# Rounded gelu values transposed by DMAs instead of TensorE, and the transpose of the key maxima moved in TensorE's order

### What is the reference?

```python
def activation_quant(x):
    scale = 127.0 / jnp.clip(jnp.max(jnp.abs(x), axis=-1, keepdims=True), EPS_Q)
    return jnp.clip(jnp.round(x * scale), -128, 127) / scale
def weight_quant(w):
    return jnp.sign(w) * jnp.mean(jnp.abs(w))
def bit_linear(x, w, b, dim_in):
    x_q = activation_quant(simple_rms_norm(x, dim_in))
    return jnp.einsum('bsd,od->bso', x_q, weight_quant(w)) + b
def _L0_ffn_ref(x, w1, b1, w2, b2):
    h = jax.nn.gelu(bit_linear(x, w1, b1, DIM), approximate=False)   # 512 -> 2048
    return bit_linear(h, w2, b2, INNER)                              # 2048 -> 512
x = x + jnp.tanh(g_xattn[0]) * _L0_xattn_ref(_layernorm(x), ctx_2048, ctx_2048)
x = x + jnp.tanh(g_ffn[0]) * _L0_ffn_ref(_layernorm(x), w1, b1, w2, b2)
```

### Which lines change?

The turning of h_int on TensorE and its copies on ScalarE and VectorE are taken out. SyncE issues one transposing DMA for each half tile, four a step, ahead of the first store. hT keeps the offset of 1536; one more matmul at the head of each `down`, of a tile filled with -1536 with the partition sums of w2's signs, takes it away. These sums are made once, in step 0, by 16 matmuls and one copy. The transpose that spreads the key maxima (`spread_k`) moves from between the two turnings to after the first product with v, and into another bank.

```diff
         def k_all_ps(n):
-            return ps_f[0][:, 0:P] if isinstance(n, int) and n <= 2 else ps_s[1][:, 1, CAUSAL:512]
+            if isinstance(n, int) and n < 3:
+                return ps_f[1][:, 0:P] if n < 2 else ps_s[1][:, 1, CAUSAL:512]
+            return ps_f[0][:, 0:P]
# SyncE
+            def move_h(f, t, half, last_step=False):
+                if half == 0 and (t == 0 or last_step):
+                    later(h_first_ready, f + t + 1)
+                elif last_step:
+                    later(h_int_ready, 3 * f + t + 1)
+                else:
+                    later(h_int_ready, 3 * f + 2 * t + half)
+                cols = slice(half * INNER // 2, (half + 1) * INNER // 2)
+                sp.dma_start_transpose(hT[t][:, 8 * half:8 * half + 8, :],
+                                       h_int[t][:, cols]).then_inc(h_moved[t][half], 16)
...
                 if not isinstance(n, int) or n >= 2:
+                    move_h(n - 2, 0, 0)
+                    move_h(n - 2, 0, 1)
+                    move_h(n - 2, 1, 0)
+                    move_h(n - 2, 1, 1)
                     store(n - 2, 0)
# ScalarE
                     exp(0)
-                    if ffn:
-                        turn_h(0, 0)
                     exp(1)
...
-                    if ffn:
-                        turn_h(1, 0)
...
-                    if ffn:
-                        turn_h(1, 1)
# TensorE
                 elif i == 0 and not (isinstance(n, int) and n == 0):
                     pe.wait_ge(max_ready, 2 * n - 1)
-                elif i == 1 and not (isinstance(n, int) and (n < 2 or n + 1 == B)):
-                    pe.wait_ge(k_top_ready, n + 2)
+                elif i == 1 and isinstance(n, int) and n == 1:
+                    pe.wait_ge(k_top_ready, 3)
...
+            def down(f, t, half, k_needed=0, last_step=False):
+                bank = ps_f[t if last_step else 0][:, :]
+                if half == 0:
+                    if t == 0 or last_step:
+                        pe.wait_ge(gelu_done, NT * NN * (f + 1))
+                    else:
+                        pe.wait_ge(down_kept, NT * f + 1 + CREDIT)
+                    if t == 0 and not last_step:
+                        pe.wait_ge(k_top_ready, k_needed)
+                    pe.matmul(bank, offset[:], w2_part[:], start=True, stop=False)
+                pe.wait_ge(h_moved[t][half], 16 * (f + 1))
+                for i in range(8 * half, 8 * half + 8):
+                    last = pe.matmul(bank, hT[t][:, i, :], w2_sign[:, i, :],
+                                     start=False, stop=i == NI - 1)
...
                     shifted(b, 0)
-                    if ffn:
-                        turn_h(f, 0, 0)
-                        if b.second:
-                            spread_k(n + 2)
-                        turn_h(f, 0, 1)
                     shifted(b, 1)
                     next_scores(0)
                     times_v(b, 0, prep)
+                    if ffn and b.second:
+                        pe.wait_ge(gelu_done, NT * NN * n)
+                        spread_k(n + 2)
                     shifted(b, 2)
...
-                    if ffn:
-                        turn_h(f, 1, 0)
                     shifted(b, 7)
...
                     times_v(b, 7, prep)
-                    if ffn:
-                        turn_h(f, 1, 1)
                     turn_back(b, 6)
# VectorE
                 if ffn:
-                    turn_h(f, attn)
                     largest_h(f, 1, 0)
```

More of the change, by code:

```diff
@@ L231, in build @@
         hT = [sb(f"hT{t}", [P, NI, P], F16) for t in range(NT)]
+        w2_part = sb("w2_part", [P, D], F16)
+        offset = sb("offset", [P, P], F16)
         y_out = [sb(f"y_out{t}", [P, D]) for t in range(NT)]
@@ L242, in build @@
         maxT_ps = ps_s[1][0:2 * H, 0, CAUSAL:512].bitcast(F16)
-        mag_ps = ps_f[0][:, 0:2]
+        mag_ps = ps_q[1][:, 1, 0:2]
         def k_all_ps(n):
-            return ps_f[0][:, 0:P] if isinstance(n, int) and n <= 2 else ps_s[1][:, 1, CAUSAL:512]
+            if isinstance(n, int) and n < 3:
+                return ps_f[1][:, 0:P] if n < 2 else ps_s[1][:, 1, CAUSAL:512]
+            return ps_f[0][:, 0:P]
         b1_part = [h_int[i][0:BIAS].bitcast(BF16) for i in range(2)]
@@ L323, in build @@
         h_int_ready = sem("h_int_ready")
-        h_turned = sem("h_turned")
-        hT_ready = sem("hT_ready")
+        w2_summed = sem("w2_summed")
+        w2_part_ready = sem("w2_part_ready")
+        h_moved = [[sem(f"h_moved{t}{half}") for half in range(2)] for t in range(NT)]
         down_ready = sem("down_ready")
@@ L443, in _ @@
             pipeline(sp, step, first=3)
+            for t in range(NT):
+                for half in range(2):
+                    move_h(B - 1, t, half, last_step=True)
             store(B - 1, 0)
@@ L470, in _ @@
             pool.memset(dq_partsT[:], 0.0).then_inc(bias_cleared, 1)
+            order.link(pool.memset(offset[:], -ROUND16))
             pool.memset(ones_f[:], 1.0).then_inc(consts_made, 1)
@@ L721, in keep_oT @@
                     act.activation(oT[p % 4][:], ps_q[p % 2][:, 0, :], ACT.Copy).then_inc(oT_ready, 1)
[L723 to L728, removed]
                 def keep_down(t):
@@ L780, in step @@
                     keep_oT(5)
-                    if ffn:
-                        turn_h(1, 0)
-                    else:
+                    if not ffn:
                         take_weights((6,))
@@ L786, in step @@
                     keep_oT(7)
-                    if ffn:
-                        turn_h(1, 1)
-                    else:
+                    if not ffn:
                         take_weights((7,))
+                        act.wait_ge(w2_summed, 1)
+                        act.activation(w2_part[:], ps_f[0][:, :], ACT.Copy).then_inc(w2_part_ready, 1)
                 else:
                     square(1, 1)
-                    turn_h(0, 0)
-                    turn_h(1, 0)
                 if ffn and attn:
@@ L902, in turn_back @@
                     elif not (isinstance(n, int) and n == 0):
-                        pe.wait_ge(hT_ready, 2 * (NT * (n - 1) + 1))
+                        pe.wait_ge(gelu_done, NT * NN * n)
                 for t in range(NT):
@@ L956, in turn_h @@
                         pe.wait_ge(gelu_done, NT * NN * (f + 1))
-                else:
-                    bank = ps_f[0][:, :]
-                    if half == 0:
+                    else:
                         pe.wait_ge(down_kept, NT * f + 1 + CREDIT)
[L961 to L977, removed]
-                    last.then_inc(down_ready, 1)
+                    if t == 0 and not last_step:
+                        pe.wait_ge(k_top_ready, k_needed)
@@ new lines, in down, with sum_w2 @@
+                    pe.matmul(bank, offset[:], w2_part[:], start=True, stop=False)
[3 more added lines that the diff above has]
+                                     start=False, stop=i == NI - 1)
+                if half == 1:
+                    last.then_inc(down_ready, 1)
+            def sum_w2(piece):
+                pe.wait_ge(w_signed, piece + 1)
+                for i in range(4 * (piece - 4), 4 * (piece - 3)):
+                    last = pe.matmul(ps_f[0][:, :], ident_h[:], w2_sign[:, i, :],
+                                     start=i == 0, stop=i == NI - 1, skip_group_check=True)
+                if piece == 7:
+                    last.then_inc(w2_summed, 1)
@@ L1022, in step @@
                     shifted(b, 0)
-                    if ffn:
-                        turn_h(f, 0, 0)
-                        if b.second:
-                            spread_k(n + 2)
-                        turn_h(f, 0, 1)
                     shifted(b, 1)
                     next_scores(0)
+                    if not ffn:
+                        sum_w2(4)
                     times_v(b, 0, prep)
+                    if ffn and b.second:
+                        pe.wait_ge(gelu_done, NT * NN * n)
+                        spread_k(n + 2)
                     shifted(b, 2)
@@ L1034, in step @@
                     if ffn:
-                        down(f, 0, range(8))
-                    next_scores(2)
+                        down(f, 0, 0, n + 3 if b.second else B)
                     if not ffn:
                         spread_k(n + 2)
+                    next_scores(2)
                     turn_back(b, 0)
@@ L1042, in step @@
                     if ffn:
-                        down(f, 0, range(8, NI))
+                        down(f, 0, 1)
                     turn_back(b, 1)
@@ L1047, in step @@
                     next_scores(4)
+                    if not ffn:
+                        sum_w2(5)
                     turn_back(b, 2)
@@ L1068, in step @@
                         scores(nxt, 9)
+                        sum_w2(6)
+                        sum_w2(7)
                         total_mag()
                     if ffn:
-                        down(f, 1)
```

(9 more changed lines are left out.)

### What does the profiler show before the change?

The page is one execution under the profiler, slowest core; times in us unless marked ns, Lnnn a source line. Parts: engine busy times, 40 slices in busy tenths (PEclk is TensorE's granted clock), DMA queues, the critical chain, the costliest instruction groups (busy, mean ns, idle before and its releaser), DMA issues.

```text
span 426.8 us, 7722 instructions
## 1 busy us (share of the span) xinstructions
PE 322.3 (76%) x2268; PEld 184.7 (43%) x2282; DVE 308.3 (72%) x713; ACT 250.6 (59%) x369; POOL 220.1 (52%) x395
## 2 busy tenths in 40 slices
PE   0235676679979798589878799679987997797776
PEld 0222344336634465245643465345633563354333
DVE  3998878977699668767689658976797477535442
ACT  2728457586547664567537564575647764865570
POOL 5300132544854575535754475655764576567561
PEclk9999999698999899989999699999999999999899
DMA  5999952520044202620045201530053101000001
GB/s 189 329 238 327 270 158 69 156 62 14 2 142 150 56 2 92 181 61 13 0 126 161 59 0 72 174 99 3 2 167 102 28 2 49 2 0 27 25 2 49
DMA packets 41808, 39.04 MB, mean 91 GB/s; under 512 B 4191, under 2 KB 32863, under 8 KB 41189
## 3 DMA queue, kind: packets, MB, share of 16 engines
q1 hardware_dynamic: 39086, 30.26, 24.8%
q10 hardware_dynamic: 2688, 8.39, 5.4%
HBM read 21.31 MB, written 4.19 MB: 60 GB/s over the span
## 4 chain that ended last, share of the span: by engine, by line
PE 24%; DVE 22%; POOL 19%; issue 15%; ACT 9%; SPq 4%; DMA 2%; POOLq 1%; ACTq 1%; DVEq 0%
PE ps_q L891 6%; POOL h_int L524 4%; POOL pT L571 4%; PE ps_f L975 4%; DVE neg_max L1190 4%; SPq L364 4%; ACT junk L700 3%; PE ps_f L937 3%; PE ps_s L872 2%; PE ps_f L966 2%; POOL lim_h L505 2%; PE ps_q L817 2%; DVE xn L1120 2%; POOL gain_h L499 2%; POOL inv_h L510 2%
## 5 line engine op out<-in xcount | busy, mean ns | idle before, releaser
L710 ACT ACTIVATE pT<-ps_s,exp_scale 128x768 f32<-128x768 f32 x64 | 57.6, 900 | 61.4 <-PE ps_s L873 61.3
L571 POOL TENSOR_SCALAR_AFFINE_SELECT pT<-pT 128x256 f32<-128x256 f32 x128 | 51.8, 428 | 64.2 <-ACT pT L710 61.6
L1190 DVE TENSOR_REDUCE neg_max<-ps_s 128x3 f32<-128x384 f32 x128 | 65.1, 551 | 16.7 <-PE ps_s L851 16.5
L937 PE MATMUL ps_f<-w_sign,yT 128*128 128x512 f16 x256 | 70.0, 398 | 6.2 <-ACT h L694 4.5
L975 PE MATMUL ps_f<-w_sign,hT 128*128 128x512 f16 x256 | 59.3, 379 | 5.8 <-ACT hT L726 4.7
L891 PE MATMUL ps_q<-pT,v_aug 128*64 128x256 f32 (+1 forms) x512 | 59.3, 355 | 3.9 <-POOL pT L571 3.7
L694 ACT ACTIVATE h<-ps_f,dq_y 128x512 f32<-128x512 f32 x64 | 42.4, 682 | 18.2 <-PE ps_f L941 17.9
L891 PEld LDWEIGHTS ps_q<-pT,v_aug 128*64 128x64 f32 x512 | 32.8, 143 | 27.6 <-issue 11.9
L1291 DVE TENSOR_REDUCE amax_h<-h 128x1 f32<-128x1024 f32 x32 | 38.2, 1211 | 8.4 <-ACT h L694 8.4
L846 PE MATMUL ps_s<-k_stack,q_stack 96*128 96x128 f16 x128 | 30.1, 235 | 14.4 <-DMA q_stack<-ql 7.8
L937 PEld LDWEIGHTS ps_f<-w_sign,yT 128*128 128x128 f16 x256 | 24.2, 102 | 35.9 <-ACT h L694 10.9
(11 more groups left out here) (131 smaller groups left out, 661.3 us busy)
## 6 DMA issues: line engine op xcount, KB each, us to landing
x_in<-in_x SPq DMA_DIRECT2D x8, 512.0 KB, 3.5
kT<-in_ctxT SPq DMA_DIRECT2D x8, 512.0 KB, 4.5
v_in<-in_ctx SPq DMA_DIRECT2D x8, 512.0 KB, 3.6
h<-in_w1T ACTq DMA_DIRECT2D x4, 1024.0 KB, 8.1
k_stack<-kh SPq DMA_DIRECT2D x64, 64.0 KB, 2.4
q_stack<-qh SPq DMA_DIRECT2D x64, 64.0 KB, 2.1
h<-in_w2T ACTq DMA_DIRECT2D x4, 1024.0 KB, 5.7
out_y<-y_out SPq DMA_DIRECT2D x16, 256.0 KB, 2.1
```

What stands on the lines that cost most here:

```text
L571: last = pool.affine_select(out=diag, in_=diag, pattern=[[0, 2], [1, P]], compare_op=ALU.is_ge, fill=0.0, base=0, channel_multiplier=-1)
L710: act.activation(pT[p % 4][:], ps_s[0][:, :, 0:CAUSAL], ACT.Exp, scale=exp_scale[b.par][:]).then_inc(exp_done, 1)
L937: pe.matmul(ps_f[k % 2][:, :], yT[:, c, t, :], w1_sign[:, c, cols], start=c == 0, stop=False)
L1190: dve.tensor_reduce(neg_max[:, :, ORDER[i]], score_bank(i)[:, 0:CAUSAL].rearrange("p (s k) -> p s k", k=P), AX.X, ALU.max, negate=True).th ...
```

### How fast was the old version?

| | |
|---|---|
| median of 3 runs | 431.06 us (427.05 to 439.77) |
| profiled execution, its own time | 428.56 us |
| its span in the profile | 426.8 us |
| PE (TensorE matmul) busy | 322.3 us, 76% |
| DVE (VectorE) busy | 308.3 us, 72% |
| ACT (ScalarE) busy | 250.6 us, 59% |
| POOL (GpSimd) busy | 220.1 us, 52% |
| chain of waits that ended last | PE 24%, DVE 22%, POOL 19%, issue 15%, ACT 9% |

### What was predicted before the run?

No engine was taken to bound the kernel, but a chain of waits through all in each step. Net 14 - 3 - 4 - 1 = 6 to 7 us gave 424 us, range 408 to 456 us.

### What happened to the run time?

Run time went up by 0.67%.

The changed kernel took 433.08 us (median of 20 runs, 429.65 to 439.9) where the kernel before took 430.77 us (20 runs, 426.71 to 439.77): a ratio of 1.0067, 95% interval 1.0038 to 1.0097. It is slower by 0.4 to 1.0%. Medians further down stand beside ratios of undisturbed runs alone, which is why the two do not always divide exactly.

A forecast was written before the change was run, and what follows sets the result against it.

The forecast's parts named there:

- Together about 2 us in each of seven steps, 14 us: Steps running attention and feed-forward: removing transposes and copies was to save about 2 us each, 14 us in all.
- 1 us of TensorE's wait at the turning: Between first and second score products: 1 us counted as gained from TensorE's 1.9 us wait for rounded values.
- 0.5 us of ScalarE's copy: On ScalarE behind the first exponential: removing the copy of transposed values was to gain 0.5 us a step.
- the last turning, 0.62 us: Last transposes of h_int, 0.62 us: said to delay attention's last transposes and the statistics opening the next step.
- Moving the key maxima delays VectorE about 1 us off the path: Moved transpose of the key maxima: was to delay VectorE about 1 us without lengthening the path.
- 4 to 5 us each, partly overlapped: Transposing DMAs replacing the TensorE transposes: estimated time of each, from store and load rows; hardly a loss expected.
- The strongest way to the other side: Transposing DMAs take 7 us or more and serialize: `down` ends 5 us late in seven steps, x load slips; 465 us.
- The last step's bare round trips cost some 4 us: Last step: the DMA round trips, not hidden behind other work, were to add some 4 us.
- The sums in step 0 about 1 us: Step 0: making the partition sums of w2's signs was to add about 1 us.
- 14 - 3 - 4 - 1: Whole kernel: 14 us saved, less 3 extra matmuls' time, 4 last round trips, 1 sums; net 6 to 7 us.

### Why was the prediction wrong?

The prediction was 424 us, 408 to 456 us, a gain of 7 us; measured were 433.08 against 430.77 us, ratio 1.0067 (1.0038 to 1.0097).

**The main cause of the outcome is TensorE's granted clock.** Without the turnings, TensorE did less in the stretch between a step's first two exponentials and was then granted half its clock (1.2 instead of 2.4 GHz) for longer: 34.1 us instead of 17.1 us between the first and fifth exponentials of seven steps, where it holds up attention. The same step of the same instructions (but for unread transposes at its end) took 46.06 us at full clock and 47.77 us with 6.8 us of half clock. With unread transposes put into two gaps of each step and nothing else altered, the median clock went from 0.925 to 0.971 and the changed kernel from 433.08 us (1.0067) to 425.55 us (0.9861, interval 0.9817 to 0.9904). A like filling (28 instead of 40 transposes a step) took the kernel before from a clock of 0.956 to 0.972 and left its time where it was, at 1.0001 (0.9948 to 1.0054). So the clock takes 2.1% from the changed kernel, which is 1.4% faster than the one before when the clock is kept up.

**The step that failed** is "Together about 2 us in each of seven steps, 14 us", the gain from the turnings taken away. It failed twice. First, it took every instruction that stayed at the duration it had in the trace of before. In the first five steps the second exponential did come 1.0 to 2.2 us sooner behind the first. By the third, most of that was lost again in step 2, since the first eight products with v took 1.55 us at half clock where they take 0.87 us at full clock. The six ordinary steps (all seven but the third) together got 2.5 us longer. Second, it counted 1 us of TensorE's wait at the turning and 0.5 us of ScalarE's copy as gained, and another wait was due right behind them. In the traces of both kernels with their gaps filled, the six ordinary steps took 268.6 us before the change and 269.0 us after it. In step 2, at full clock in both, the second exponential came 1.3 us sooner, but the first product with v only 0.4 us (0.6 us in steps 5 and 6), since TensorE now waited 0.87 us for the exponentials that GpSimd masks.

**That the last turning, 0.62 us, "delays the last transposes of attention"**: in step 2 nothing of it reaches the end of the step. It is 17.55 us from GpSimd's `lim_h` of tile 1 (the limit by which it scales h) to the next step with the turning and 17.55 us without; GpSimd rounds and masks there without a break, and TensorE waits for it. In steps 1, 3 and 6 of the changed kernel the same stretch was 0.6 to 0.7 us longer than before, as GpSimd had to wait there for attention, which came late. In the two kernels with their gaps filled it is the same in the first five steps, to 0.03 us.

**"Moving the key maxima delays VectorE about 1 us off the path"**: the size was about right and the rest wrong. VectorE's key scaling began 0.9 to 1.6 us later behind the opening of the step in the ordinary steps that have it (and 1.9 to 2.8 us later than with the transpose put back). It then fell on two small GpSimd operations that the rest of the step hangs on, which took 2.4 instead of 0.9 us in two steps, and 8.4 instead of 5.6 us over five. With TensorE's gaps filled and the key maxima's transpose put back where it was, the seven steps were 4.4 us shorter in the trace, and the six ordinary ones 4 us shorter than those of the kernel before with its gaps filled. In the measured time (0.9836 against 0.9861) the intervals overlap; without the filling, putting it back made the seven steps of a trace 5.8 us shorter, but the time was 433.51 us. So the traces suggest a loss of some 4 us here, and the times do not prove it.

**The DMAs, "4 to 5 us each, partly overlapped"**: too high; one landed 2.8 us after its issue, and tile 1's down matmuls did not wait. The strongest way to the other side, DMAs of 7 us and more that serialize (465 us), did not come about. It was the right place to look for a loss, and the wrong mechanism. The Trainium skill, "DMA: Bandwidth & Descriptors", section "Latency and other measured facts", gives a transposing DMA with a non-contiguous middle dimension 261 GB/s, by which 256 KB would be an estimated 1.0 us of transfer; here they land after 2.8 us in all.

**The ends.** "The last step's bare round trips cost some 4 us": the part behind the last `y_int` grew by 1.5 us; against the changed kernel without its DMAs (426.75 us) it is longer by 3.3 us, so the round trips were priced nearly right and the turnings that went from there were left out. "The sums in step 0 about 1 us": the start grew by 2.2 us, of which 0.7 us was there before the first sum was made, so some 1.5 us. These are single executions, and this last part alone was 28.5 to 31.2 us in the six traces of kernels with the DMAs.

**The sum.** The prediction's own terms, 14 - 3 - 4 - 1, make 6 us, and with the clock held up the changed kernel was 1.4% of 430.77 us, 6 us, faster. That they agree is luck. In the traces of the two filled kernels the whole gain of the seven steps, 3.4 us, lies in step 3, where VectorE of the kernel before stood still for 2.94 us and that of the changed kernel did not. Why it did is not known and no run tests it, and where the rest of the 6 us comes from the traces do not show.

### What carries over to other kernels?

Work on TensorE that looks like pure cost may be what keeps its clock up: before it is taken out, look at what TensorE does before and after that place in the windows with the granted clock, and price the matmuls behind it at both levels (here 0.87 and 1.55 us for the same eight). Whether a loss is the clock's can be tested in one run, by unread transposes in the places where TensorE waits anyway, together with a like filling in the kernel before. A wait that is taken away is worth only what the next wait leaves of it: here, of 1.3 us by which the second exponential came sooner, GpSimd's masking left 0.4 us. And when an instruction of one engine is moved, look at what then runs beside what: the delay itself may be off the path, and the neighbour that it now slows may not.

### What did the runs show of the hardware that was not expected?

- The clock is not tied to one gap. Filling the gap ahead of the slow stretch (1.0018) and filling the one at the end of the step, some 20 us earlier than the next slow stretch (0.9985), brought much the same time; both together did most (0.9861). Why work so far ahead helps is not shown, and the trace of the second has hardly less half clock between the first and fifth exponentials (30.7 us) than without any filling (34.1 us). The same instructions after the same wait of 2.66 us met the half clock in one trace and not in another; the Trainium skill, "TensorE: Matmul & The Clock Gate", Part 1, also says that the same kernel may differ in this from run to run; here the mean clock of 20 runs of the changed kernel lay between 0.909 and 0.936.
- A transposing DMA of 256 KB holds the issuing queue for 1.24 us, a plain store of 256 KB for 0.37 us, and the 32 of them go with 33,800 more packets under 512 B (4,191 to 37,983).
- In the kernel before, and before with the filling, VectorE stood still for 2.65 and 2.94 us at the opening of step 3 with nothing to wait for that the profile shows; the changed kernel does not, its first exponential of that step comes 3.3 us sooner behind `y_int`, and the step is 1.8 us shorter, the largest gain of any step. Without this wait in the kernel before, the change would look worse than it does. Its cause was not looked for. The timeline of the kernel before, and then of the changed kernel:

```profile
175.16 1.29 DVE L1106 BATCH_NORM_STATS2 bn_q<-x_in 128x6 f32<-128x512 f32 x2 [2.65 <-issue]
```

```profile
176.21 1.27 DVE L1107 BATCH_NORM_STATS2 bn_q<-x_in 128x6 f32<-128x512 f32 x2
```
